# A routed expert stage: rows gathered by group index, narrower products between the routing sets, the sums in overlapped blocks

## What was changed

- The two groups of a token are ordered by group index, no longer by score: `sel[0]` marks the lower one, `sel[1]` the higher one. So all rows of set 0 lie in tiles of groups 0 to 2, and their 20 gathers wait only until those tiles are stored (`bounds`); the 20 of set 1 wait for all.
- The product with the token numbers moves from GpSimd to VectorE in this stage. There is one `in_hot` buffer for each visit, so no one-hot set waits for a product, and the order of building them changes, in all stages that route.
- The scale products are put in pairs between the one-hot products; the shift needs three products, not six, out of the group gates in 4 extra rows of `gatesT`, and stands behind the last one-hot product. VectorE adds it to `h` ahead of the loop.
- The weights of the two choices are two sigmoids of ScalarE, in place of an exponential, an addition, a reciprocal and a product.
- The sums and norms are done in six units (set, up to 4 blocks) in a software pipeline: the sum of a unit, its centring, square, variance, reciprocal root, and the addition to `h` on VectorE.
- The warming matmuls ahead of the loop (2) are gone; those at the end of the stage are 3, not 7.

```diff
 def route_slots_dve(core, r, dve, step, times_token=False):
+    def tile(k):
         nc.vector.tensor_tensor(r.tile_hot[k][:], core.iota_h..., r.slot_tile_h..., ALU.is_equal).then_inc(r.tile_hot_set, 1)
-        if k >= 2:
-            dve.wait_ge(r.hot_used, k - 1)
-        nc.vector.tensor_tensor(r.in_hot[k % 2][:], ...
+        if times_token:
+            dve.wait_ge(r.tile_hot_set, k + 1)
+            nc.vector.tensor_tensor(r.tile_hot[k][:], r.tile_hot[k][:],
+                                    core.token_h[:].unsqueeze(2).broadcast_to([TW, TILES, nt]),
+                                    ALU.mult).then_inc(r.tile_hot_ready, 1)
+    def lane(k):
+        nc.vector.tensor_tensor(r.in_hot[k][:], ...
+    tile(0)
+    for k in range(r.v):
+        if k + 1 < r.v:
+            tile(k + 1)
+        lane(k)
...
 def stage_ffn0(nc, core):
         def _(pool):
+            nc.gpsimd.tensor_tensor(core.h[:], core.h[:], core.x[:], ALU.add).then_inc(x_added, 1)
+            pool.wait_ge(any_ready, 1)
+            ...                                  # five small operations: sel[1], then sel[0]
+            pool.sem_inc(sel_ready, 1)
...
-            route_hot_pool(core, r, pool)
...
-            tiles_pool(core, r, pool)
-            combine_pool(core, r, cb, pool)
+            tiles_pool(core, r, pool, weights)
+            pool.wait_ge(r.stored_ready, 1)
+            for g in range(2):
+                for b in range(YB):
+                    at = pool.value_load(r.stored_i[0:1, g * YB + b:g * YB + b + 1], ...)
+                    pool.wait_ge(r.y_stored[b], at)
+                    pool.sem_inc(r.pairs_stored, 1)
+                pool.wait_ge(r.pairs_stored, (g + 1) * YB)
+                for i in range(TILES):
+                    for v in range(2 * g, 2 * g + 2):
+                        at = v * TILES + i
+                        pool.indirect_dma_start(cb.got[v][i][:], None, r.y_rows,
+                                                bass.IndirectOffsetOnAxis(ap=r.slot_i[:, at:at + 1], axis=0)
+                                                ).then_inc(got_loaded[g][i], 16)
...
         def _(pe):
             route_hot_pe(core, r, pe, 0)
-            ...                                  # six scale products
+            scales([0, 1])
             route_hot_pe(core, r, pe, 1)
-            ...                                  # six shift products
+            scales([2, 3])
             route_hot_pe(core, r, pe, 2)
+            scales([4, 5])
             route_hot_pe(core, r, pe, 3)
-            keep_warm(core, pe, 6, 2)
+            ...                                  # three shift products
             pe.wait_ge(scale_copied, 6)
-            tiles_pe(core, r, pe)
+            tiles_pe(core, r, pe, lambda: pe.wait_ge(shift_added, 3))
             tiles_left_pe(r, pe)
-            combine_pe(core, r, cb, pe, core.w("f0_b2", NG))
-            pe.wait_ge(total_ready, 6)
-            ...                                  # six centrings, then six variances
-            keep_warm(core, pe, 7, 7)
+            for u in range(len(units)):
+                add(u)
+                if u >= 1:
+                    variance(u - 1)
+                centre(u)
+            variance(len(units) - 1)
+            keep_warm(core, pe, 0, 3)
         def _(act):
-            nc.scalar.activation(top.ex[:], top.diff[:], ACT.Exp).then_inc(ex_ready, 1)
+            for k in range(2):
+                nc.scalar.activation(top.weight[k], top.diff[:], ACT.Sigmoid, scale=2.0 * k - 1.0).then_inc(den_set, 1)
...
+            for u, (g, i0, n) in enumerate(units):
+                ...                              # scale the unit's rows
+                if u >= 2:
+                    root(u - 2)
+                if u >= 1:
+                    square(u - 1)
         def _(dve):
-            softmax2_dve(core, dve, step, top, ex_ready, 1)
-            dve.sem_inc(den_set, 1)
...
+            for u, (g, i0, n) in enumerate(units):
+                ...                              # sum the unit's rows, add z
+                if u >= 2:
+                    finish(u - 2)
+                if u >= 1:
+                    scale_centred(u - 1)
+            finish(len(units) - 2)
+            scale_centred(len(units) - 1)
+            finish(len(units) - 1)
```

More of the change, by code:

```diff
@@ L319, in __init__ @@
         self.slot_i = sb("slot_i", [TW, v * TILES], I32)
-        self.in_hot = [sb(f"in_hot{i}", [TW, TILES, SLOTS], F16) for i in range(2)]
+        self.in_hot = [sb(f"in_hot{i}", [TW, TILES, SLOTS], F16) for i in range(v)]
         self.tile_hot = [sb(f"tile_hot{i}", [TW, TILES, nt], F16) for i in range(v)]
@@ L328, in __init__ @@
         self.expert = sb("expert", [1, nt], I32)
-        self.stored_f = sb("stored_f", [1, YB])
-        self.stored_i = sb("stored_i", [1, YB], I32)
+        self.stored_f = sb("stored_f", [1, bounds * YB])
+        self.stored_i = sb("stored_i", [1, bounds * YB], I32)
         self.rows = [sb(f"rows{i}", [SLOTS, D]) for i in range(ring)]
@@ L462, in route_slots_dve @@
                             ALU.min).then_inc(r.expert_ready, 1)
-    for k in range(r.v):
+    def tile(k):
         nc.vector.tensor_tensor(r.tile_hot[k][:], core.iota_h[:, 0:nt].unsqueeze(1).broadcast_to([TW, TILES, nt]),
@@ L483, in route_ids_dve @@
         step(nc.vector.tensor_copy(r.slot_i[:], r.slot[:].rearrange("p v t -> p (v t)")))
-        step(nc.vector.tensor_scalar(r.stored_f[:], core.w("iota", 1)[:, 0:YB], r.tiles_to[0:1, r.e:r.e + 1], -1 / YB,
-                                     ALU.subtract, ALU.mult))
+        for i, e in enumerate(bounds or [r.e]):
+            step(nc.vector.tensor_scalar(r.stored_f[:, i * YB:(i + 1) * YB], core.w("iota", 1)[:, 0:YB],
+                                         r.tiles_to[0:1, e:e + 1], -1 / YB, ALU.subtract, ALU.mult))
         step(nc.vector.tensor_scalar(r.stored_f[:], r.stored_f[:], (YB / 2 - 0.5) / YB, ROUND, ALU.add, ALU.add))
@@ L534, in tiles_credit_dve, with tiles_pool @@
     dve.sem_inc(r.y_out, YB)
-def tiles_pool(core, r, pool):
+def tiles_pool(core, r, pool, between=None):
     pool.wait_ge(core.zero_stored, 16)
@@ L546, in tiles_pool, with tiles_pe @@
                                 ).then_inc(r.rows_loaded[j % r.ring], 16)
-def tiles_pe(core, r, pe):
+        if between is not None and j == r.ring - 1:
+            between()
+def tiles_pe(core, r, pe, begin=None):
     nc, hm, up, ring = core.nc, r.hm, r.up, r.ring
@@ L578, in tiles_pe @@
     turn(0, 1)
+    if begin is not None:
+        begin()
     first(0, 0)
@@ L665, in __init__ @@
         self.summed = [st.sb(f"summed{i}", [TW, D]) for i in range(4)]
-        self.gatesT = [st.sb(f"gatesT{i}", [gate_rows, T]) for i in range(groups)] if gate_rows else []
+        self.gatesT = [st.sb(f"gatesT{i}", [gate_rows[i], T]) for i in range(groups)] if gate_rows else []
         self.got_loaded = [st.sem(f"got_loaded{i}") for i in range(TILES)]
@@ L2363, in stage_ffn0 @@
     sb, sem = st.sb, st.sem
-    r = Routed(nc, st, core, G0 * E0, 4, 2 * H0 + HM, HM, HM, True, 2 * UN)
-    cb = Combine(st, r, 2, NG)
+    r = Routed(nc, st, core, G0 * E0, 4, 2 * H0 + HM, HM, HM, True, 2 * UN, bounds=2)
+    SUM_AT = 64
+    cb = Combine(st, r, 2, [NG, SUM_AT + G0])
+    got_loaded = [cb.got_loaded, [st.sem(f"got_loaded_more{i}") for i in range(TILES)]]
     GS = G0 + 1
@@ L2376, in stage_ffn0 @@
     weight = sb("weight", [TW, 4, TILES])
-    both = [sb(f"both{g}", [TW, TILES, NG]) for g in range(2)]
+    both = [sb("both0", [TW, TILES, NG]), sb("both1", [TW, TILES, SUM_AT + G0])]
+    sel = sb("sel", [TW, 2, TILES, G0], F16)
+    either = sb("either", [TW, TILES, 1], F16)
     total = [core.x, core.z]
[L2379 to L2382, removed]
+    scale = [core.sq2, core.rstd2]
+    RING = UN
+    scaled, summed = ([x[0:TW] for x in r.rows[k * RING:(k + 1) * RING]] for k in range(2))
+    steps, pool_steps, logits_ready, logits_copied, scores_ready, diff_ready, den_set, both_ready, weight_ready = map(
+        sem, ["steps", "pool_steps", "logits_ready", "logits_copied", "scores_ready", "diff_ready", "den_set",
               "both_ready", "weight_ready"])
[L2384 to L2387, removed]
+    any_ready, sel_ready, x_added, scale_ready, scale_copied, shift_ready, shift_added = map(
+        sem, ["any_ready", "sel_ready", "x_added", "scale_ready", "scale_copied", "shift_ready", "shift_added"])
+    total_ready, tot_centred, tot_squared, tot_var, tot_rstd, tot_normed = map(
+        sem, ["total_ready", "tot_centred", "tot_squared", "tot_var", "tot_rstd", "tot_normed"])
     n0, a0, t0 = core.norms, core.affines, core.pairs
@@ L2391, in stage_ffn0, with cols, wide @@
     core.pairs += NC_
[L2392 to L2401, removed]
+    gb_at = AT["f0_gb"][0]
+    units = [(g, 4 * b, min(4, TILES - 4 * b)) for g in range(2) for b in range(3)]
+    def cols(u):
+        return slice(units[u][1] * TW, (units[u][1] + units[u][2]) * TW)
+    def wide(u):
```

(154 more changed lines are left out.)

46 lines of the change are left out of this document (27 added, 19 removed).

## The program it belongs to

```python
def _topk_gate(logits, k, n):                # top 2, softmax over the two
    v, i = jax.lax.top_k(logits, k)
    sc = jax.nn.softmax(v, axis=-1)
    return jnp.sum(jax.nn.one_hot(i, n) * sc[..., None], axis=-2)

x = _layernorm(inp, ln_g, ln_b)              # inp is itself a layernorm of h
for g in range(G):                           # gates of the group, then of its experts
    h = relu(x @ W1[g, e] + b1[g, e])        # hidden width 512
    y = sum over e of gate[g, e] * (h @ W2[g, e] + b2[g, e])
    part = _layernorm(x + y, gln_g[g], gln_b[g])
out = inp + sum over g of group_gate[g] * part
h = h + out
```

## Baseline

| What | us |
|---|---|
| Median of 3 runs | 833.09 (830.76 to 833.19) |
| The profiled execution | 829.62 |
| Its span in the trace | 827.8 |
| TensorE busy in the span | 639.7 (77%) |
| VectorE, ScalarE, GpSimd busy | 342.6, 309.0, 282.3 |
| First row number list of the stage ready | at 170.06 |
| The stage's last addition into `h` ends | at 350.04 |

### Profiler output for the unedited kernel

The page is one execution under the profiler, slowest core; times in us unless marked ns, Lnnn a source line. Parts: engine busy times, 40 slices in busy tenths (PEclk is TensorE's granted clock), DMA queues, the critical chain, the costliest instruction groups (busy, mean ns, idle before and its releaser), DMA issues. The chain is left out here.

```text
span 827.8 us, 17490 instructions
## 1 busy us (share of the span) xinstructions
PE 639.7 (77%) x5947; PEld 482.6 (58%) x5947; DVE 342.6 (41%) x886; ACT 309.0 (37%) x741; POOL 282.3 (34%) x294
## 2 busy tenths in 40 slices
PE   8888872789999992758955993697839967883886
PEld 3344541569999971325834991355528835561775
DVE  0258538612222232224453221254364425756664
ACT  0455242236655641234252661363402226131341
POOL 0001002657644576500007507232046170003750
PEclk9999896579999975879985995695659997985998
DMA  9900000539999921000017951000068610036660
GB/s 290 353 3 3 3 1 26 205 91 355 366 359 343 327 64 34 2 0 2 3 27 248 338 176 45 11 2 2 20 198 245 189 49 9 1 125 215 201 197 27
DMA packets 59267, 106.64 MB, mean 129 GB/s; under 512 B 8564, under 2 KB 35892, under 8 KB 58564
## 3 DMA queue, kind: packets, MB, share of 16 engines
q1 hardware_dynamic: 52036, 92.07, 33.0%
q0 software_dynamic: 7168, 13.72, 5.6%
HBM read 91.48 MB, written 14.26 MB: 128 GB/s over the span
## 5 line engine op out<-in xcount | busy, mean ns | idle before, releaser
L564 PE MATMUL banks<-f_xTt,f_w 128*128 128x128 f32 x1152 | 160.3, 285 | 7.7 <-DVE f_sums L3010 7.7
L544 POOL DMA_INDIRECT f_rows<-z_rows,f_ids x144 | 136.2, 946 | 82.4 <-PE banks L556 40.0
L564 PEld LDWEIGHTS banks<-f_xTt,f_w 128*128 128x128 f32 x1152 | 146.5, 199 | 11.8 <-issue 9.6
L611 ACT ACTIVATE f_hid<-banks,f_w 128x128 f32<-128x128 f32 x352 | 100.4, 368 | 78.6 <-PE banks L564 78.6
L573 PE MATMUL banks<-f_w,f_hid 128*128 128x128 f32 x800 | 109.1, 277 | 2.5 <-DVE f_hid L2837 2.1
L573 PEld LDWEIGHTS banks<-f_w,f_hid 128*128 128x128 f32 x800 | 98.4, 192 | 6.1 <-issue 3.7
L706 POOL DMA_INDIRECT f_got<-y_rows,f_slot_i x80 | 78.4, 980 | 67.1 <-POOLq L701 33.4
L639 DVE COPY f_y<-banks 128x128 f32<-128x128 f32 x112 | 32.7, 292 | 145.4 <-PE banks L573 139.4
L424 POOL TENSOR_TENSOR f_tile_hot<-f_tile_hot,token_h 104x640 f16<-104x640 f16 (+2 forms) x10 | 19.7, 1984 | 159.3 <-DVE f_tile_hot L464 159.1
L622 ACT ACTIVATE f_silu<-banks 128x512 f32<-128x512 f32 (+1 forms) x56 | 28.3, 505 | 81.5 <-PE banks L564 81.5
L744 PE MATMUL banks<-small,f_summed 104*128 104x104 f32 x80 | 24.1, 452 | 37.8 <-DVE f_summed L728 36.9
(11 more groups left out here) (456 smaller groups left out, 1010.0 us busy)
## 6 DMA issues: line engine op xcount, KB each, us to landing
f_w<-in_f_experts SPq DMA_DIRECT2D x88, 514.0 KB, 5.1
f_w<-in_f_experts SPq DMA_DIRECT2D x24, 384.0 KB, 4.5
f_w<-in_f_w SPq DMA_DIRECT2D x32, 256.0 KB, 3.2
y_rows<-f_y SPq DMA_DIRECT2D x112, 64.0 KB
y_rows<-zero SPq DMA_DIRECT2D x1, 4096.0 KB, 28.2
f_down<-in_f_w SPq DMA_DIRECT2D x1, 4096.0 KB, 13.3
f_rows<-z_rows,f_ids POOLq DMA_INDIRECT x144, 5.2
z_rows<-f_ztok SPq DMA_DIRECT2D x4, 520.0 KB
```

Source lines behind the costliest of these rows:

```text
L544: pool.indirect_dma_start(r.rows[j % r.ring][:], None, core.z_rows, bass.IndirectOffsetOnAxis(ap=r.ids[:, j:j + 1], axis=0)).then_inc(r.ro ...
L564: mm = nc.tensor.matmul(core.bank[2 + b % 2][:, m * SLOTS:(m + 1) * SLOTS], r.w[b % UN][:, m * D:(m + 1) * D], r.xT[b % 2][:], start=True, ...
L611: nc.scalar.activation(r.hid[b % 2][:, m, :], core.bank[2 + b % 2][:, m * SLOTS:(m + 1) * SLOTS], func, bias=r.w[b][:, 2 * r.hm * D + m:2 ...
```

## Measured

The edit saved 5.2% of the run time.

The changed kernel takes 789.53 us (median of 4 runs, 785.49 to 791.81) against 832.13 us (4 runs, 830.76 to 833.19): a ratio of 0.9484, 95% interval 0.9441 to 0.9527, or 42.6 us less. The profiled executions have spans of 788.2 and 827.8 us, 39.6 us apart; the four runs of the changed kernel lie up to 6.3 us apart, so what follows reads the stage in the traces.

The account below looks back on a forecast made before the run. Three serial stretches bound the stage: TensorE before and in the loop, GpSimd's 40 gathers and the tail behind it. 7 + 10 + 13 = 30 us, with small terms elsewhere leaving 28: 805 us, range 797 to 817.

Parts of the forecast that it names:

- the sum: Whole changed stage: 7 from the loop, 10 from the gathers and 13 behind them make 30 us less.
- an earlier loop: Loop over tiles: starts and ends 7 us earlier, itself unchanged at about 1.87 us a tile.
- The tail: Last gather's end to last addition: 23.9 us becomes 11 with blocks overlapped, so 13 less.
- The gathers: Behind the loop: set 0's 20 gathers fill GpSimd's 10.23 us idle gap; all 40 run unbroken, 10 us earlier.
- The start: Before the loop: row numbers some 9 us earlier with the shift moved; about 2 us lost to half clock.
- The other stages: Reordered one-hot sets may give 1 us in other routed stages; fewer warming matmuls may cost 2 to 3 in the next.
- The rival named ahead: Loop: first twenty tiles at half clock, 1.87 us more each, lose 37 us, about 842 us; slower has chance 0.03.

## Review

### Why the time fell by 42.6 us, and where the prediction missed

**The main cause.** The stage became 38.1 us shorter in the traces (241.5 to 203.3 us), by four steps in series: the loop ends 8.5 us earlier, the stream of gathers 7.7 more, the work behind the last gather is 14.1 us shorter, and the next stage begins 7.9 us sooner behind the last addition. The prediction had the first three and not the fourth. The fourth came mainly from GpSimd: in the kernel before it made the last additions, and the next stage waited for its drain (the instruction with which an engine ends a stage), which ended 8.58 us behind the last of them.

**The step that failed: the sum ended at the last addition.** The prediction counted 7 us for an earlier loop, 10 for the gathers and 13 for the work behind them, 30 us up to the last addition into `h`; 30.3 were measured. That the sum came so close is in part luck, as its terms were off by 1.5, -2.3 and 1.1 us. It took for granted that the next stage follows that addition at the same distance in both kernels. In the kernel before, the distance was 9.80 us, and the first matmul of the next stage, with its wait of 10.46 us for the barrier, stood in the timeline right behind the rows that were read. GpSimd made the last additions there, and it was ready for the barrier only 8.58 us behind its last instruction. In the changed kernel VectorE makes them, GpSimd ends with a gather 9.8 us earlier, its 8.56 us run beside VectorE's work, and the distance is 1.94 us. This was tried from both sides. With one clearing of 10 elements on GpSimd, put behind the last norm of the changed kernel, the distance was 9.80 us again. With GpSimd's last scalings and additions of the kernel before moved to VectorE, all else kept, it fell to 3.3 us and the stage by 9.0 us. So of the 7.9 us at the border GpSimd's drain accounts for about 6.5 (9.80 less 3.3). The other 1.4 us, from 3.3 to 1.94, go with the warming matmuls: with seven of them TensorE was ready for the barrier 2.1 us behind VectorE's last addition, with three 0.65 us; their number alone was not tried. Added to the forecast, the border's 7.9 us would have made 36 us and a time of 797, the edge of the range. The rest of the 14.6 us by which the measured gain exceeds the forecast of 28 are smaller terms: 2 us of net loss counted for other stages that gained 1.5 in the traces, and 3.0 us between the traced executions and the medians.

**The tail: forecast 13, measured 14.1.** The reason given, blocks overlapped with the gathers, held: with the same instructions but all sums ahead of all norms, 21.9 us lay between the last gather's end and the last addition, not 9.8, and the kernel took 802.25 us. Taking the work off GpSimd in the kernel before cut its 23.9 us only to 21.2.

**The gathers: forecast 10, measured 7.7.** They do run as one stream, one each 1.28 us, and they set the end: when both sets waited for all tiles, the first gather came 8.5 us later, the last addition 8.0 us later, and the kernel took 797.82 us. Wrong was that the lower groups' tiles are stored early enough to fill all of GpSimd's wait ahead of the gathers: GpSimd still waited 2.49 us for a store of their results, and only the rest of its idle time of 10.23 us was won. A gather's end in the timeline tells when GpSimd was done with it, not when the rows had landed: in the changed kernel ScalarE still waited for the last gather until 313.25, 1.6 us behind the gather's end at 311.67. The trace agrees there with the Trainium skill, Perfetto Trace Analysis, section "DMA Instruction — SWDGE (GPSIMD)": the profiled end of such a transfer is that of generating its descriptors.

**The start: forecast 9 less 2, measured 9.4 and 8.5.** By the prediction the list of row numbers comes earlier because TensorE makes the shift products later. TensorE did set when the list was ready: the last one-hot product followed the scale products without a gap, and VectorE had waited 3.24 us for it. With the shift products put back ahead of that product, the list came 2.2 us later and the stage was 1.8 us longer, but the time of 790.42 us can't show it. Not all of the 9.4 us is the shift, though: 2.8 were gained ahead of the first one-hot product, which began 31.2 us into the stage, not 34.1. TensorE turned the gates there 4.5 us sooner (26.2, not 30.7), which the prediction did not count, and then waited 1.43 us for VectorE's first sets. From the second one-hot product on VectorE kept pace although it had one more product for each set: with GpSimd idle beside it, one comparison of 104x640 took 0.82 us and the product 0.82 us; in the kernel before, with GpSimd at work in most of that time, the same comparison took 1.22 to 1.87 us, and GpSimd's product 2.44 us beside VectorE's work but 1.25 us with VectorE idle. That agrees with the Trainium skill, GPSIMD Engine Reference, section "8. Key points", by which GpSimd and VectorE share their SBUF interfaces and get in each other's way, among others where VectorE has two inputs in SBUF. For the warming matmuls, 2 us were set aside and 1.0 went. The loop of the kernel before began in part at half clock too: there the first two sets of 8 products took 1.87 and 1.82 us, in the changed kernel the first three 1.99, 1.91 and 1.92, and at full clock a set takes 1.06.

**The other stages: forecast 1 gained and 2 to 3 lost, measured neither.** The next stage takes 59.1 us before and 59.5 after. In the last routed stage GpSimd's two products take 4.38 and 4.39 us one behind the other, and the row numbers come 21.6 us after that stage's first matmul in both; in the first one behind the changed stage they come at 21.2 and 21.1. So the new order of the one-hot sets changes next to nothing there. The spans differ by 1.5 us more than the stage, as the sum of larger terms: the stages ahead were 1.7 us longer in the changed kernel, while the attention stage ahead of the middle one of the three later routed stages took 51.3 us, not 53.3, and that routed stage 99.9, not 101.6. At the border between these two the granted clock was 1.00 in the changed kernel (547 to 551) and 0.50 in the kernel before (584 to 588); why it rose earlier there wasn't tried.

The rival named ahead, a low clock through the first twenty tiles, did not come about: full clock was granted from a window 9 us behind the loop's first matmul on.

### What to carry to other kernels

Follow a stage's end to the first instruction of the next, and not only to its last useful result: a barrier waits for each engine's last instruction and for what the engine does behind it. Here the engine that issues the indirect transfers needs 8.6 us behind its last instruction, so it is the one to be done first, and the closing arithmetic belongs on another. A stream of gathers that sets the end is worth starting on the part of the data that is ready first, and the arithmetic behind it worth doing in blocks, so that only the last block's is left when the stream ends.

### What the runs showed of the hardware that was not expected

GpSimd's drain at the end of a stage takes long where GpSimd issued indirect transfers in it, whether the last one is 37 us back or has just been issued, and, but for the last routed stage, the longer the more there were:

| Kernel and stage | Indirect transfers | Drain ends behind the last instruction, us |
|---|---|---|
| before, this stage | 104 | 8.58 |
| after, this stage | 104 | 8.56 |
| after, with a late clearing | 104 | 8.75 |
| the same with half of the gathers back | 84 | 7.12 |
| before, the next two routed stages | 44 each | 3.99, 3.66 |
| after, the next two routed stages | 44 each | 3.67, 3.66 |
| before and after, the last routed stage | 32 | 4.03, 3.88 |
| before and after, the two attention stages behind this stage | none | 0.08 |

From 44 to 104 that is 0.082 us for each transfer (8.58 less 3.66, by 60). The rows that are moved grow with the number in these stages, so which of the two counts is not shown. The last routed stage, with 3.9 to 4.0 us for 32, doesn't fit that line; why wasn't tried. What GpSimd does in this time the traces don't show either.
